# Perceiver layer on one core: the gate and up products of the feed-forward turned over (weights stand, 512 tokens move), and loads moved across stage seams

**Trace summary.** One profiled execution on the slowest core, in us unless ns is written; L12 is line 12 of the kernel. 1 busy time (PEld: TensorE's weight loads), 2 busy tenths in 40 slices (PEclk: granted clock), 3 DMA queues, 4 the chain that ended last, 5 costly groups with the idle time before them and its releaser, 6 DMA issues. The chain is left out here.

```text
span 1689.7 us, 23822 instructions
## 1 busy us (share of the span) xinstructions
PE 1406.5 (83%) x6792; PEld 838.4 (50%) x6792; DVE 1283.0 (76%) x2303; ACT 660.6 (39%) x1302; POOL 120.1 (7%) x184
## 2 busy tenths in 40 slices
PE   5999768887887887859999957989837998896998
PEld 5766345565565564634444424555523443344554
DVE  5999589999999999933888882788755999996111
ACT  2333455666656666620222223555511222222000
POOL 1010000000000000000000000000001332232000
PEclk8999888998999998979999978999958999997999
DMA  8999554554554554554363552111116522200111
GB/s 300 337 404 412 185 170 158 166 196 145 178 199 142 180 198 140 183 222 169 125 226 147 197 201 75 50 39 62 37 52 229 180 99 80 106 0 25 50 62 62
DMA packets 113853, 261.50 MB, mean 155 GB/s; under 512 B 10448, under 2 KB 39024, under 8 KB 111120
## 3 DMA queue, kind: packets, MB, share of 16 engines
q1 hardware_dynamic: 89616, 186.48, 31.7%
q10 hardware_dynamic: 24192, 74.46, 11.7%
HBM read 195.66 MB, written 58.75 MB: 151 GB/s over the span
## 5 line engine op out<-in xcount | busy, mean ns | idle before, releaser
L2138 PE MATMUL psum<-gu,x 128*128 128x512 bf16 x1024 | 236.4, 396 | 34.3 <-DVE silu L2081 20.3
L1415 PE MATMUL psum<-big,lat 128*128 128x512 f32 x512 | 223.8, 598 | 16.3 <-DMA lat<-latent_d 16.3
L2138 PEld LDWEIGHTS psum<-gu,x 128*128 x1024 | 103.7, 101 | 166.8 <-issue 56.0
L1132 PE MATMUL psum<-at_t,kr 128*128 128x512 f32 x256 | 136.6, 683 | 43.2 <-ACT at_t L1017 43.2
L1415 PEld LDWEIGHTS psum<-big,lat 128*128 128x128 f32 x512 | 97.7, 192 | 137.2 <-issue 137.2
L1113 PE MATMUL psum<-kr_t,qs 128*128 128x257 f32 x512 | 117.6, 382 | 7.2 <-ACT qs L977 4.8
L2021 ACT ACTIVATE mid<-mq 128x512 bf16 (+1 forms) x64 | 40.3, 630 | 191.1 <-POOL mq L283 191.1
L693 PE MATMUL psum<-big 128*128 128x512 f32 x256 | 112.5, 595 | 0.0
L2167 PE MATMUL psum<-down,shared 128*128 128x512 bf16 x512 | 111.1, 379 | 0.2
L1113 PEld LDWEIGHTS psum<-kr_t,qs 128*128 128x128 f32 x512 | 95.4, 190 | 30.2 <-issue 12.3
L1132 PEld LDWEIGHTS psum<-at_t,kr 128*128 128x128 f32 x256 | 52.7, 216 | 108.2 <-issue 102.0
(11 more groups left out here) (186 smaller groups left out, 2546.7 us busy)
## 6 DMA issues: line engine op xcount, KB each, us to landing
w<-in_gate_up SPq DMA_DIRECT2D x18, 1024.0 KB, 5.6
rows<-in_bit_w ACTq DMA_DIRECT2D x32, 512.0 KB, 7.3
big<-in_gate_up SPq DMA_DIRECT2D x16, 1024.0 KB, 8.8
gate_up_q<-q SPq DMA_DIRECT2D x32, 512.0 KB, 3.4
raw<-in_bit_w ACTq DMA_DIRECT2D x32, 512.0 KB, 6.0
gu<-gate_up_q SPq DMA_DIRECT2D x16, 1024.0 KB, 6.6
w<-in_down SPq DMA_DIRECT2D x12, 1024.0 KB, 10.3
kv<-in_ctx SPq DMA_DIRECT2D x36, 256.0 KB, 3.4
```

Source lines behind the costliest of these rows:

```text
L1132: ins = pe.matmul(banks[6 + cc][:, :], kr[:, u, j, cc * P:(cc + 1) * P], at_t[:, j, :], start=j == 0, stop=j == NC - 1)
L1415: ins = pe.matmul(banks[2 * u + hf], lat[:, u, h, :], wo[:, h, hf * 512:(hf + 1) * 512], start=h == 0, stop=h == H - 1)
L2138: ins = pe.matmul(banks[2 * s + half], x3[:, t, c, :], gu[:, v, half:2 * PPC:2, c * P:(c + 1) * P], start=c == 0, stop=c == JL - 1)
```

**Timings so far.**

| | before |
|---|---|
| time, median of 3 runs | 1690.1 us (1687.82 to 1691.9) |
| the profiled execution: time, span | 1691.49 us, 1689.7 us |
| granted TensorE clock, mean over the span | 0.919 of full speed |
| TensorE busy (matmul) | 1406.5 us, 83% |
| VectorE busy | 1283.0 us, 76% |
| ScalarE busy | 660.6 us, 39% |
| GpSimd busy | 120.1 us, 7% |
| HBM read, written | 195.66 MB, 58.75 MB |

**Computes.**

```python
def _quantize_mx(x, ebits, mfrac, emax_elem, max_norm):   # along the last axis
    xb = x.reshape(shp[:-1] + (shp[-1] // 32, 32))
    amax = jnp.max(jnp.abs(xb), axis=-1, keepdims=True)
    scale = jnp.exp2(jnp.clip(jnp.floor(jnp.log2(amax)) - emax_elem, -127, 127))
    return (_quantize_elem(xb / scale, ebits, mfrac, max_norm) * scale).reshape(shp)

def _L0_ffn_ref(x, w_gate, w_up, w_down):    # x (1024, 1024); 4096 inner columns
    gate = _q_act(x) @ _q_w(w_gate).T
    up = _q_act(x) @ _q_w(w_up).T
    inter = jax.nn.silu(gate) * up
    return _q_act(inter) @ _q_w(w_down).T

x = x + _L0_xattn_ref(_layernorm(x), ctx_512, ...)
x = x + _L0_attn_ref(_layernorm(x), ...)
x = x + _L0_ffn_ref(_layernorm(x), ...)
```

**Modification.** Gate and up are turned over. A block of 128 weight columns stands in TensorE and four tiles of tokens, 512 columns, move; the tokens are worked in two halves of 512. The weights are laid out so that the 128 columns of a group are the same element (0 to 31) of 128 different blocks; so the 32 elements of a block come from 32 groups, and a block's maximum is a running maximum over them, elementwise. Two groups make a pair: ScalarE takes its silu and, later, the magnitudes of the product (the upper 16 bits of each float), VectorE the product and the running maximum. When a half is done, VectorE makes the scales and quantizes pair by pair, and GpSimd multiplies the scale back in and writes the result as bfloat16, in the layout that the down part takes as standing operand. There are no transposes and no copies to place. Gate and up weights pass through a ring of four groups of 512 KB and are read once for each half of the tokens. The magnitudes of the raw down pieces are taken by ScalarE, two pieces at a time.

At the seams: the first four groups of weights and the first four tiles of x are loaded into the memory of the attention weights at the end of self attention; the first tile of latents is loaded at the end of cross attention, into memory that held weights of that stage; a fold of queries past the last turn is left out; the output stage's last product goes through the heads in groups, and each ternary matrix is loaded when the group whose memory it takes is done.

```diff
+RING = 4
+TH = N // 2
+PH = BLK // 2
...
-        self.wkr = sb(stack, "wkr", [P, H // 2, DC])
+    def __init__(self, nc, es, stack, sb, shared):
+        self.wkr = shared[:, :].rearrange("p (h c) -> p h c", c=DC)
...
+class FeedInputs:
+    def __init__(self, nc, es, big, gate_up_q, x3_d):
+        halves = big[:, :, :].bitcast(BF16).rearrange("p h d -> p (h d)")
+        quarter = H * D // 2
+        self.gu = halves[:, 0:quarter].rearrange("p (s n e) -> p s n e", s=RING, n=2)
+        self.x3 = halves[:, quarter:2 * quarter].rearrange("p (t c k) -> p t c k", t=NT, c=JL)
+        self.rest = halves[:, 2 * quarter:4 * quarter]
+        self.x2 = big[:, 0:H // 2, :].rearrange("p h d -> p (h d)").rearrange("p (t d) -> p t d", d=D)
+        self.gate_up_q, self.x3_d = gate_up_q, x3_d
+        self.gu_in = [Signal(nc, es, f"p5_gu_in{s}", 16) for s in range(RING)]
+        self.x3_in = [Signal(nc, es, f"p5_x3_in{k}", 16) for k in range(2)]
+    def load_weights(self, sp, n):
+        j = n % BLK
+        sp.dma_start(self.gu[:, n % RING, :, :],
+                     self.gate_up_q[2 * j:2 * j + 2].rearrange("n p e -> p n e"))\
+            .then_inc(self.gu_in[n % RING].sem, 16)
+    def load_tiles(self, sp, part, tiles):
+        sp.dma_start(self.x3[:, tiles, :, :],
+                     self.x3_d[tiles].rearrange("t p (c k) -> p t c k", c=JL))\
+            .then_inc(self.x3_in[part].sem, 16)
...
+                sp.wait_ge(lat_stored.sem, lat_stored.at(1))
+                sp.dma_start(first.wkr.rearrange("p h c -> p (h c)"),
+                             latent_d[0].rearrange("p h t -> p (h t)")).then_inc(wo_in.sem, 16)
...
+                            if not last:
+                                folded_queries(act, turn + 1)
...
-                with pe.Fori(1, TURNS) as turn:
+                with pe.Fori(1, TURNS - 1) as turn:
                     steps(turn, False)
+                steps(TURNS - 1, False, True)
...
-        lat = sb(st, "lat3", [P, 2, H, P])
+        lat = [shared[:, :].rearrange("p (h t) -> p h t", h=H), sb(st, "lat3", [P, H, P])[:, :, :]]
...
+                sp.dma_start(x[:, 0, :], x_v[0]).then_inc(x_in[0].sem, 16)
+                sp.dma_start(lat[1], latent_d[1]).then_inc(lat_in[1].sem, 16)
+                sp.dma_start(x[:, 1, :], x_v[1]).then_inc(x_in[1].sem, 16)
                 sp.dma_start(gains[:, :, :], a["gains"][:, 0:3, :]).then_inc(fixed_in.sem, 16)
-                for u in range(2):
-                    sp.dma_start(lat[:, u, :, :], latent_d[u]).then_inc(lat_in[u].sem, 16)
-                    sp.dma_start(x[:, u, :], x_v[u]).then_inc(x_in[u].sem, 16)
...
-                sp.wait_ge(out_done.sem, out_done.at(NT))
                 for v in range(2):
                     sp.wait_ge(tern_stored[v].sem, tern_stored[v].at(3 * DT // 2))
                 tern_all = matrices(wo)
-                for m in (1, 0, 2):
+                for k, m in enumerate((1, 0, 2)):
+                    sp.wait_ge(wo_in.sem, wo_in.at(12 + k))
                     sp.dma_start(tern_all[:, m, :, :], ternary_d[m].rearrange("c p o -> p c o"))\
                         .then_inc(tern_in.sem, 16)
...
+                        dve.wait_ge(fixed_in.sem, fixed_in.at(1))
...
-                product(0, 0, 0)
+                product(0, 0, 0, True)
                 with pe.Fori(0, NT // 2 - 1) as i:
                     product(1, i, 2 * i + 1)
                     turn(2 * i)
                     product(0, i + 1, 2 * i + 2)
                     turn(2 * i + 1)
-                product(1, NT // 2 - 1, NT - 1)
+                pe.wait_ge(lat_in[1].sem, lat_in[1].at(NT // 2))
+                pe.wait_ge(x1_ready.sem, x1_ready.at(NT - 2))
+                for k, group in enumerate((1, 0, 2, 3)):
+                    for h in range(4 * group, 4 * group + 4):
+                        for hf in range(2):
+                            ins = pe.matmul(banks[2 + hf], lat[1][:, h, :],
+                                            wo[:, h, hf * 512:(hf + 1) * 512],
+                                            start=k == 0 and h % 4 == 0, stop=k == 3 and h % 4 == 3)
+                    if k < 3:
+                        ins.then_inc(wo_in.sem, 16)
+                ins.then_inc(out_done.sem, 1)
                 turn(NT - 2)
                 turn(NT - 1)
...
                 sp.dma_start(go[:, :], a["gains"][:, 3, :]).then_inc(fixed_in.sem, 16)
-                with sp.Fori(0, NT) as t:
+                with sp.Fori(0, NT - 1) as t:
                     sp.wait_ge(x2_ready.sem, x2_ready.at(t))
                     sp.dma_start(x1[:, :], x1_v[t]).then_inc(x1_in.sem, 16)
                     sp.wait_ge(x2_ready.sem, x2_ready.at(t + 1))
                     sp.dma_start(x2_v[t], x2[:, :]).then_inc(x2_stored.sem, 16)
+                sp.wait_ge(x2_ready.sem, x2_ready.at(NT - 1))
+                sp.dma_start(x1[:, :], x1_v[NT - 1]).then_inc(x1_in.sem, 16)
+                sp.wait_ge(projected.sem, projected.at(6 * NT))
+                for n in range(RING):
+                    early_in.load_weights(sp, n)
+                sp.wait_ge(x3_stored.sem, x3_stored.at(4))
+                early_in.load_tiles(sp, 0, slice(0, 4))
+                sp.wait_ge(x2_ready.sem, x2_ready.at(NT))
+                sp.dma_start(x2_v[NT - 1], x2[:, :]).then_inc(x2_stored.sem, 16)
                 sp.wait_ge(x2_stored.sem, x2_stored.at(NT))
...
+def feed_forward(nc, es, a, sb, psum, banks, x2_d, down_q, early_in):
+        x3, gu, rest, x2 = early_in.x3, early_in.gu, early_in.rest, early_in.x2
+        prod = sb(st, "prod", [P, BLK, TH])
+        v8 = sb(st, "v85", [P, 2, 2, TH], FP8)
+        amax2 = sb(st, "amax5", [P, 2, TH], BF16)
+        sizes = sb(st, "sizes", [P, 2, 2, TH], BF16)
+        scale = sb(st, "scale5", [P, TH])
+        inverse = sb(st, "inverse5", [P, TH])
+        mt = [rest.rearrange("p (j t) -> p j t", j=BLK),
+              prod[:, :, :].rearrange("p j t -> p (j t)").bitcast(BF16)
...
+        def slots(q):
+            i = q % PH
+            return prod[:, 2 * i:2 * i + 2, :]
+        def gates(q):
+            return psum[:, 4 * (q % 2):4 * (q % 2) + 2, :]
+        def ups(q):
+            return psum[:, 4 * (q % 2) + 2:4 * (q % 2) + 4, :]
+        def upper_halves(q):
+            i = q % PH
+            return prod[:, :, :].rearrange("p j t -> p (j t)").bitcast(BF16)[
+                :, 4 * i * TH + 1:4 * (i + 1) * TH:2]
+                early_in.load_tiles(sp, 1, slice(4, NT))
+                def load_pair(k):
+                    sp.dma_start(w, a["down"][DNE + 2 * k:DNE + 2 * k + 2]
+                                 .rearrange("m p j o -> p m j o")).then_inc(piece_in.sem, 16)
+                load_pair(0)
+                for n in range(RING, 2 * BLK):
+                    sp.wait_ge(up_done.sem, up_done.at(n - RING + 1))
+                    early_in.load_weights(sp, n)
+                    if n % 8 == 3 and n // 8 < PAIRS:
+                        sp.wait_ge(w_free.sem, w_free.at(n // 8))
+                        load_pair(n // 8)
+                    if n % 8 == 7 and n // 8 < 6:
+                        part = slice(n // 8 * DNE // 6, (n // 8 + 1) * DNE // 6)
                         sp.dma_start(down[:, part, :, :].rearrange("p n j o -> p n (j o)"),
                                      down_q[part].rearrange("n p e -> p n e"))\
                             .then_inc(down_in.sem, 16)
+                sp.wait_ge(up_done.sem, up_done.at(2 * BLK))
+                for h in range(2):
+                    sp.dma_start(x2[:, 4 * h:4 * h + 4, :], x2_v[:, 4 * h:4 * h + 4, :])\
+                        .then_inc(x2_in[h].sem, 16)
+                for t in range(NT):
+                    sp.wait_ge(res_ready.sem, res_ready.at(2 * t + 2))
+                    sp.dma_start(out_v[t], x2[:, t, :]).then_inc(res_stored.sem, 16)
+                sp.wait_ge(res_stored.sem, res_stored.at(NT))
...
+                mt_ready.open(pool)
+                pool.wait_ge(w_rounded.sem, w_rounded.at(PAIRS))
+                for q in range(2 * PH):
+                    i = q % PH
+                    pool.wait_ge(v8_ready.sem, v8_ready.at(q + 1))
+                    pool.tensor_tensor(out=mt[q // PH][:, 2 * i:2 * i + 2, :], in0=v8[:, q % 2, :, :],
+                                       in1=over_first(scale[:, :], 2), op=ALU.mult)\
+                        .then_inc(mt_ready.sem, 1)
+                sizes_used.open(act)
+                for q in range(2 * PH):
+                    act.wait_ge(gate_done.sem, gate_done.at(2 * q + 2))
+                    if q >= PH:
+                        act.wait_ge(v8_ready.sem, v8_ready.at(q - PH + 1))
+                    act.activation(slots(q), gates(q), ACT.Silu).then_inc(silu_done.sem, 1)
+                    k = q // 4
+                    if q % 4 == 0 and k < PAIRS:
+                        act.wait_ge(piece_in.sem, piece_in.at(k + 1))
+                        if k > 0:
```

(138 more changed lines are left out.)

293 lines of the change are left out of this document (49 added, 244 removed).

**Predicted.** The prediction took TensorE to bound the feed-forward stage. Savings of 14 + 23 + 36 + 13 + 5 = 91 us gave 1599 us, range 1577 to 1626.

**Outcome.** Run time went down by 5.2%.

| | before | after |
|---|---|---|
| time, median of 4 runs | 1688.96 us (1686.03 to 1691.9) | 1601.99 us (1599.1 to 1603.89) |
| ratio, 95% interval | | 0.9484 [0.9461, 0.9506] |
| span of the profiled execution | 1689.7 us | 1599.9 us |
| granted TensorE clock, mean | 0.919 | 0.934 |
| TensorE, VectorE busy | 1406.5, 1283.0 us | 1357.6, 1217.6 us |

A forecast was written before the change was run, and what follows sets the result against it.

The forecast's parts named there:

- TensorE bounds the feed-forward stage: Feed-forward stage: TensorE sets its time; in gate and up, 236.4 us of about 270 us are matmul and 34.3 us idle.
- The saving of 36 us: Gate and up: from about 270 us to about 230 us, plus 4 us until the last product.
- VectorE and GpSimd keep pace: Gate and up: a pair of groups costs under 5.6 us, against 6.9 us for its 16 x 2 matmuls.
- The last half's quantizing hides behind the first half of down: Start of down: at most 44 us of quantizing and 34 us on GpSimd hide behind 55 us of matmuls.
- The early loads of the feed-forward, 14 us: Seam before feed-forward: loading first weights and tiles during the attention tail saves about 14 us; the wait was 13.69 us.
- The down part, 23 us: Down part, 134.9 us from 1550.4 us on: dropping the transposes saves about 23 us.
- The earlier seams, 13 + 5 us: Earlier seams: 13 us from TensorE's 16.3 us wait for latents; 5 us from ternary weights by groups and the omitted fold.
- The way to the other side, a ring that loads too slowly: Gate and up: 64 loads, one every 6.6 us, would make it 422 us, the time about 1785 us; slower 0.03.

**Why the total was right, and which steps were not.**

The forecast was 1599 us, in a range of 1577 to 1626; the kernel took 1601.99 us after 1688.96 us. That the total came so close is in part luck, as errors offset each other: up to the end of self attention 14.3 us were gained where 18 us were forecast, and from there on 75.5 us where it was 73 us.

**The main cause.** Gate and up were paced by VectorE, and the change relieved it. Before, VectorE was busy 29.7 of each 32 us in gate and up; its own chain for 8 steps (one step is one tile of tokens by one chunk of columns), 8 x 3.07 us and about 8 us for one raw piece of the down weights, made the period of 32.9 us, where 128 matmuls at 217 ns need 27.8 us. After, VectorE is busy 132 of 224 us there, partly because its quantizing of the second half of the tokens, 55 us with the delays told below, now falls into the down part; TensorE does its 1024 matmuls in 223.6 us without a break, and seam and gate and up together take 229.3 us where they took 277.2 us. That VectorE's load was the cause was shown by an experiment: with the operands as before, and only the quantizing of the raw pieces left out of gate and up (the down product then used other weights), gate and up fell from 258.0 to 217.6 us (counted from the second step), and the time from 1686.46 to 1646.69 us. No run tells apart what relieved VectorE in the changed kernel: the running maximum, the magnitudes on ScalarE, larger operations, or the quantizing that moved. The down part gave 27.6 us more: the 256 transposes and their evictions are gone.

**"TensorE bounds the feed-forward stage": wrong for gate and up.** The step that failed was reading the 34.3 us of TensorE's idle time as a loss beside a TensorE limit. The chain of waits of before runs through VectorE's operations for most of gate and up, and VectorE's busy time of 29.7 in every 32 us said so. Nor did all of the 34.3 us lie between the steps: 14.0 us were the two waits for loads at the seam, which another term counted, and 20.3 us waits for VectorE. The saving of 36 us was still near the mark, because it was taken as the distance from the present length to the matmuls' own time, and after the change TensorE does bound that part: between 222 and 236 us was forecast for the matmuls, and 223.6 us came. But both ends were too high. The forecast went from 270 us to 234 us, the traces from 263.2 us (the first 16 matmuls, 5.1 us, and 258.0 us) to 225.2 us, which is 38 us: 11 us of the 270 belonged to the down part, as told below, and the matmuls and the last product came out 9 us shorter than the 230 and 4 us that were put down for them.

**"VectorE and GpSimd keep pace" in gate and up: right.** TensorE never waited for them there; VectorE was busy at most 24.8 of 28 us.

**"The last half's quantizing hides behind the first half of down": wrong.** At most 44 us on VectorE and 34 us on GpSimd were forecast, side by side, against 55 us of down. They did not run side by side: the clamp took 2.31 us beside GpSimd's multiplication and 0.69 us alone, and GpSimd's took 2.92 us beside VectorE's scaling and 2.02 us alone. A pair took 3.55 us, quantizing began 3.8 us after down, the last result was there 57 us later, and TensorE waited 5.85 us; the granted clock was then 0.81 on average in the next 14 us, whose first matmuls took 0.43 us each as at the 1.2 GHz level, and the second half of down took 58.0 us where the first took 55.4 us. With GpSimd's part of the tail done by VectorE, all clamps took 0.69 us, the wait was 0.91 us, and the feed-forward 7.4 us shorter. The Trainium skill, on the page "SBUF — State Buffer", section "SBUF: two separate sides", states that GpSimd shares a pair of ports to the on-chip memory with VectorE, where VectorE's operation is in a 2-port mode or has two inputs there while GpSimd reads from there too: "an exclusive lock, not a bandwidth split", held by whichever starts first for the whole instruction. The trace agrees, with the clamp, begun while GpSimd multiplied, that ends 0.55 us after GpSimd's operation does.

**The early loads of the feed-forward, 14 us: too much.** A wait of 4.0 us remains, because the block's own boundary stays. With the loads put back at the block's beginning, in a good order, TensorE waited 10.98 us instead of 4.03 us, so 7 us hang on their being early. Against before the seam gave about 10 us: TensorE stood 9.9 and 4.1 us there before it could go on, and stands 4.0 us now. The low clock of its first matmuls was not saved: behind the waits 16 of them took 5.1 us before (granted clock 0.70), and the changed kernel's first 5.3 us had a granted clock of 0.53, with 14 matmuls.

**The down part, 23 us: too little.** It gave 27.6 us in spite of the wait above. The forecast began to count at 1550.4 us, when the second tile's transposes started, and so left the first tile's and their evictions, from 1539.1 us on, in gate and up. So the terms' errors offset each other: 14, 36 and 23 us were forecast for the seam, gate and up, and down, 73 us in all, and about 10, 38 and 27.6 us came, 75.5 us in all.

**The earlier seams, 13 + 5 us: 11 us at the first, nothing at the second.** The first matmul of the output product came 11.1 us sooner, counted from a mark, one load of cross attention that is issued at 608.5 us before and at 606.9 us after and ahead of which nothing was changed. With only the fold left out it came 2.8 us sooner; with the new order of loads as well, but the latents loaded late, 8.3 us; the early load itself gave the last 2.8 us (one trace of each kernel). Most of it is the wait inside the new block: from its first load to the first matmul it was 11.2 us and is 0.3 us. A store kept part of the gain back: cross attention ends when the last latents (1 MB) have landed. Moved forward among the loads of output weights and latents, that store took 9.3 us where it took 3.9 us, so TensorE finished 7.2 us sooner and the block ended only 1.8 us sooner (1.5 us of both ahead of the mark). The ternary matrices by groups gave nothing that shows: self attention's first matmul waited 5.8 us before and 6.1 us after, the wait being for the block's boundary and not for the weights. No run undid that part alone.

**The way to the other side, a ring that loads too slowly: it did not come.** The 64 loads of 512 KB landed in 3.7 us (median), and TensorE had no wait for them.

**What to carry to other kernels.**

Where two engines are both near 90% busy, look at which one is equally busy in every window and whose chain makes the period; leaving one part of its work out tells it in one run. Work of VectorE and GpSimd that is planned side by side has to be priced from rows where both run, or be put in sequence on one of them. A load put ahead of a block's end competes with the store that ends the block, so the wait that it removes comes back in part as a later end.

**What was not expected of the hardware.**

- One tensor operand on VectorE, a clamp of 128 x 1024 float32 to fp8, took 0.69 us alone; two tensor operands of the same size took 1.22 us. Both were held up where they began while GpSimd multiplied: the clamp to 2.31 us, and the scaling, in gate and up, to 2.13 us. The product, one operand of which lies in the matmuls' output memory (psum in the rows), took 1.21 us beside the same multiplication.
- The same effect may have sat in gate and up before the change: the first step of a raw piece's maximum (128 x 512 bfloat16) took 1.29 us and stood beside GpSimd's multiplication in the trace, and an operation of the same size took 0.43 us in the changed kernel with GpSimd idle. No run tested that apart.
- A 1 MB store on ScalarE's queue took 3.9 us when the loads issued ahead of it on SyncE's queue were done, 5.5 and 6.9 us (two kernels) when it was issued 5.5 and 4.2 us behind the first of 2 MB of such loads, and 9.3 us when it was issued 4.6 us behind the first of 3 MB.
